# A 17x17 depthwise convolution regrouped from four-row to two-row blocks, with the residual and the tail rearranged

## What was changed

The rows of the image are grouped by two instead of four. A channel's Toeplitz matrix is now 64 x 576 instead of 128 x 640, and partitions 64 to 127 hold the other 32 channels. All of the matrices are 9.4 MB (32 x 128 x 576 x 4 bytes) and have a place each; none is reused. The Toeplitz slice is now the stationary operand (64x64) and x1 the moving one (64x128); four channels use the four 64x64 quarters of the array, with nine shifts each: 16 x 9 x 4 = 576 matmuls instead of 320.

`mixed` puts out two-row blocks: 32 matmuls with 64 stationary and 64 moving columns for each group of two samples, instead of 8 with 128 and 128. VectorE adds it to a second copy of the input (`xadd`, 2 MB) in one instruction of 128x512 where there were two of 128x256. The residual's layer 0 part is computed a second time in the output's layout (four matmuls of 512 columns per group, between steps 4 to 7 of the convolution) and added by VectorE to a third copy of the input (`xres`, 2 MB); the products with `turn` are gone. Banks 4 and 5 are used for it, so step 8 waits for those additions. The block transposes are now one per sample, on contiguous 512-element rows, and alternate with the statistics. GELU reads PSUM itself; the eight ScalarE copies of y are gone. The first Toeplitz load waits for the last `built` matmul.

```diff
-                for gy in range(GY):
-                    last = mm(ps[:, MIXED[b] + gy // 4, P * (gy % 4):P * (gy % 4) + P], u[:, b, P * gy:P * gy + P], wr, start=True, stop=True)
-                    if gy % 4 == 3:
+                wrv = wr.rearrange("p (h f o) -> p f h o", h=BH, f=2)
+                for g in range(GR):
+                    for f in range(2):
+                        last = mm(ps[64 * f:64 * f + 64, MIXED[b] + g // 8, 64 * (g % 8):64 * (g % 8) + 64],
+                                  u[:, b, 64 * g:64 * g + 64], wrv[:, f, :, :], start=True, stop=True)
+                    if g % 8 == 7:
                         last.then_inc(x1_psum, 1)
...
-                for d in range(-DELTA, DELTA + 1):
-                    for ch in range(2):
-                        rows = x1[:, CP * ch + cp, (DELTA + d) * B:(DELTA + d + GY) * B]
-                        t = toep(2 * cp + ch).rearrange("p (x s) -> p x s", s=SLOT)
-                        last = mm(ps[C * ch:C * ch + C, cp // 4, P * (cp % 4):P * (cp % 4) + P], rows,
-                                  t[:, :, JY * (DELTA - d):JY * (DELTA - d) + JY], start=d == -DELTA, stop=d == DELTA)
-                last.then_inc(ch_done, 2)
+            def residual(b):
+
+                for bh in range(BH):
+                    for jy in range(ROWS):
+                        rows = slice(C * bh, C * bh + C)
+                        last = mm(ps[C * jy:C * jy + C, RES_BANK[b] + bh, :], wr[rows, C * bh:C * bh + C],
+                                  u[rows, b, :].rearrange("p (g j x) -> p j g x", j=ROWS, x=N)[:, jy, :, :],
+                                  start=True, stop=True)
+                last.then_inc(res_psum, 1)
+
+            for t in range(STEPS_T):
...
+                if t == 8:
+                    pe.wait_ge(res_ready, 8)
                 for d in range(-DELTA, DELTA + 1):
+                    for r in range(2):
+                        for j in range(2):
+                            rows = slice(64 * r, 64 * r + 64)
+                            last = mm(ps[64 * j:64 * j + 64, 2 * (t // 4) + r, NBG * (t % 4):NBG * (t % 4) + NBG],
+                                      taps(2 * t + j)[rows, 64 * (DELTA - d):64 * (DELTA - d) + 64],
+                                      x1v[rows, 2 * t + j, :, DELTA + d:DELTA + d + GR],
+                                      start=d == -DELTA, stop=d == DELTA, skip_group_check=True)
+                last.then_inc(ch_done, 1)
+                if t in (4, 5, 6, 7):
+                    if t >= 6:
+                        pe.wait_ge(res_ready, 2 * (t - 5))
+                    residual(t - 4)
...
+            for i in range(B):
+                dve.wait_ge(res_psum, i // 2 + 1)
+                tt(xres[:, i, :], xres[:, i, :], ps[:, RES_BANK[i // 2] + i % 2, :], ALU.add).then_inc(res_ready, 1)
...
-            for t in range(8):
-                nc.vector.transpose(dwt[:, :, 16 * t:16 * t + 16].rearrange("p g n -> p n g"),
-                                    dw[:, :, 16 * t:16 * t + 16].rearrange("p c n -> p n c")).then_inc(dwt_ready, 1)
+            def transposed(b):
+                nc.vector.transpose(dwt[:, b, :, :], dw[:, GR * b:GR * b + GR, :]).then_inc(dwt_ready, 1)
...
-            for b in range(B4):
-                stat(b)
+            transposed(0)
+            transposed(1)
+            stat(0)
+            transposed(2)
+            stat(1)
+            transposed(3)
+            stat(2)
+            transposed(4)
+            stat(3)
             gather(0)
+            transposed(5)
             stat(4)
             spread(0)
+            transposed(6)
             stat(5)
             variance(0)
+            transposed(7)
             stat(6)
+            affine(0)
             stat(7)
             gather(1)
-            affine(0)
```

More of the change, by code:

```diff
@@ L51 @@
 PAD = K // 2
-DELTA = PAD // JY
-GYP = GY + 2 * DELTA
-GH = GY // 2
+ROWS = 2
+GR = N // ROWS
+DELTA = PAD // ROWS
+GRP_PAD = GR + 2 * DELTA
 HPIX = PIX // 2
-SLOT = (2 * DELTA + 1) * JY
+SLOT = (2 * DELTA + 1) * ROWS
 TW = N * SLOT
-EDGE = 2 * N - 1
 HID = C // 8
-CP = C // 2
+CH = C // 2
+STEPS_T = C // 4
+NBG = B * GR
 TAPS2 = 64 + TAPS
@@ L67 @@
 GF = GY // 2
-SLOTS1, SLOTS2 = 21, 28
-TGROUP = 7
-TGROUPS = [(i, TGROUP) for i in range(0, SLOTS1 + SLOTS2, TGROUP)] + [(i, 5) for i in range(SLOTS1 + SLOTS2, C, 5)]
+TGROUP = 4
+TGROUPS = range(0, CH, TGROUP)
 def constants():
@@ L146, in constants, with build @@
         "project": project.reshape(P, -1), "expand": expand.reshape(HM, -1),
-        "turn": np.concatenate([
-            np.kron(np.eye(JY), np.eye(N)[::-1]).reshape(P, JY, N).transpose(0, 2, 1).reshape(P, P),
-            np.full((P, P), 1 / P)], 1),
+        "gmean": np.full((P, P), 1 / P),
     }
     return {k: np.ascontiguousarray(v, dtype=np.float32) for k, v in out.items()}
-def build(nc, x, x_turned, weights, consts, out):
+def build(nc, x, x_turned, x_rows, x_out, weights, consts, out):
     ctx = ExitStack()
@@ L164, in build @@
         x0 = sb("x0", [P, GY, COLS])
-        x1 = sb("x1", [P, C, GYP * B])
-        arena = sb("arena", [P, 18432])
-        toep1 = sb("toep1", [P, SLOTS1, TW])
+        x1 = sb("x1", [P, CH, B * GRP_PAD])
+        x1v = x1[:, :, :].rearrange("p c (b g) -> p c b g", b=B)
+        xadd = sb("xadd", [P, 2, B, CH * (GR // 2)])
+        xres = sb("xres", [P, B, HPIX])
+        arena = sb("arena", [P, 11776])
+        toep1 = sb("toep1", [P, CH // 2 * TW])
         ops2 = arena[:, 0:8192].rearrange("p (g b n) -> p g b n", g=GY, b=B)
         hop = arena[:, 8192:8192 + 4 * B * HM].rearrange("p (q b m n) -> p q b m n", q=2, b=B, m=2)
-        opc_rows = arena[:, 12288:14336].rearrange("p (x n) -> p x n", x=XH)
+        opc_rows = toep1[:, 0:2048].rearrange("p (x n) -> p x n", x=XH)
         opc = opc_rows[0:OPK]
-        proj = arena[:, 14336:15360].rearrange("p (g q n) -> p g q n", g=GF, q=2)
-        mixc_rows = arena[:, 15360:15360 + GRP // 2 * JY * COEF].rearrange("p (g n) -> p g n", g=GRP // 2)
+        proj = toep1[:, 2048:3072].rearrange("p (g q n) -> p g q n", g=GF, q=2)
+        mixc_rows = toep1[:, 3072:3072 + GRP // 2 * JY * COEF].rearrange("p (g n) -> p g n", g=GRP // 2)
         mixc = mixc_rows[0:TAPS2]
-        toep2 = arena[:, 0:SLOTS2 * TW].rearrange("p (c n) -> p c n", c=SLOTS2)
+        taps1 = toep1[:, :].rearrange("p (c n) -> p c n", c=CH // 2)
+        taps2 = arena[:, 0:CH // 2 * TW].rearrange("p (c n) -> p c n", c=CH // 2)
         nat = sb("nat", [P, B4 * PIX])
         u = nat[:, :].rearrange("p (b n) -> p b n", b=B4)
[L179 to L182, removed]
+        dw = x0[:, :, :].rearrange("p g n -> p (g n)").rearrange("p (n c) -> p n c", c=CH)
+        dwt = xadd[:, :, :, :].rearrange("p k b n -> p (k b n)").rearrange("p (b g x) -> p b g x", b=B, g=GR)
+        y = nat[:, :].rearrange("p (b n) -> p b n", b=B)
         xr = nat[:, 0:GF * COLS].rearrange("p (g n) -> p g n", g=GF)
@@ L199, in build @@
         w2, b1 = net2[:, 0:3 * TAPS2].rearrange("p (j k) -> p j k", j=3), net2[:, 3 * TAPS2:]
-        tables = sb("tables", [P, 2 * P])
-        turn, gmean = tables[:, 0:P], tables[:, P:2 * P]
+        gmean = sb("gmean", [P, P])[:, :]
         tail = sb("tail", [P, 3 * P + HID + 4])
@@ L230, in build @@
         t_in = [sem(f"t_in{g}") for g in range(len(TGROUPS))]
+        in_add, in_res = sem("in_add"), sem("in_res")
         out_done = sem("out_done")
@@ L247, in build @@
         x1_psum, x1_ready = sem("x1_psum"), sem("x1_ready")
-        ch_done, dw_ready, dwt_ready = sem("ch_done"), sem("dw_ready"), sem("dwt_ready")
-        y_psum, y_saved, y_stat = sem("y_psum"), sem("y_saved"), sem("y_stat")
+        ch_done, dw_act, dw_dve, dwt_ready = sem("ch_done"), sem("dw_act"), sem("dw_dve"), sem("dwt_ready")
+        y_psum, y_stat = sem("y_psum"), sem("y_stat")
         gm_in, gm_out, ve_ready, rstd_ready, affine_ready = (
@@ L254, in build @@
         bias_ready = sem("bias_ready")
-        res_psum, res_saved, out_ready = sem("res_psum"), sem("res_saved"), sem("out_ready")
+        res_psum, res_ready, out_ready = sem("res_psum"), sem("res_ready"), sem("out_ready")
         block = ctx.enter_context(nc.Block())
         SMALL = [(early, consts["early"]), (net1, weights["net1"]), (net2, weights["net2"])]
-        TAIL = [(expand, consts["expand"]), (tables, consts["turn"]), (tail, weights["tail"])]
+        TAIL = [(expand, consts["expand"]), (gmean, consts["gmean"]), (tail, weights["tail"])]
         def flat(t):
             a = t[:]
+            if len(a.shape) == 2:
+                return a
             if len(a.shape) == 3:
@@ L266, in flat, with taps @@
             return a.rearrange("p a b c -> p (a b c)") if len(a.shape) == 4 else a
[L268 to L275, removed]
+        def taps(c):
+            return taps1[:, c, :] if c < CH // 2 else taps2[:, c - CH // 2, :]
         NAT = [6, 0, 4, 0]
         MIXED = [2, 6, 2, 4]
-        FEW = CP // 8
-        EARLY = 2
-        EARLY_BANK = [4, 5]
```

(141 more changed lines are left out.)

7 lines of the change are left out of this document (removed).

## What the kernel has to compute

```python
# layer 0: a 7x7 filter made per sample, applied in the spectrum, then a channel mix wr
x = ifft2(einsum('bchw,oc->bohw', filtered_spectrum, wr)).real + x
# layer 1
y = depthwise_conv(x, dw_w)                  # 17x17, 64 channels, padding 8
y = einsum('oc,nchw->nohw', pw_w, y)         # 64x64
y = (y - mean) * rsqrt(var + 1e-5)           # over (c, h, w) of each sample
y = gelu(y * gamma + beta)
g = sigmoid(silu(mean_hw(y) @ fc1.T + fc1_b) @ fc2.T + fc2_b)
out = x + y * g[:, :, None, None]
```

## The kernel as it stood

| | |
|---|---|
| measured time | 136.43 us (136.03 to 138.83) |
| the profiled execution's own time | 136.54 us |
| its span | 134.8 us |
| TensorE busy / its weight loads | 117.3 us (87%) / 96.8 us (72%) |
| VectorE, ScalarE, GpSimd busy | 58.7, 40.2, 17.8 us |
| mean granted clock of TensorE | 0.953 |
| HBM read / written | 26.91 MB / 2.10 MB |

### Its profile

One profiled execution on the slowest core, in us unless ns is written; L12 is line 12 of the kernel. 1 busy time (PEld: TensorE's weight loads), 2 busy tenths in 40 slices (PEclk: granted clock), 3 DMA queues, 4 the chain that ended last, 5 costly groups with the idle time before them and its releaser, 6 DMA issues.

```text
span 134.8 us, 3167 instructions
## 1 busy us (share of the span) xinstructions
PE 117.3 (87%) x1396; PEld 96.8 (72%) x1396; DVE 58.7 (44%) x155; ACT 40.2 (30%) x94; POOL 17.8 (13%) x14
## 2 busy tenths in 40 slices
PE   7998499999789999999899999999969666898830
PEld 7724432464479989898899999999959655696720
DVE  0002998359990225272900000000000998982882
ACT  3002005528996111011001110111011300777930
POOL 8922970005000000000000000000000000033000
PEclk9999955999999999999999999999999999999965
DMA  4999999999000000000999999999910000000367
GB/s 121 364 403 413 375 396 426 426 425 433 37 2 0 5 0 0 5 0 21 362 431 420 431 420 426 411 429 423 388 47 0 0 5 0 0 0 0 140 223 265
DMA packets 5373, 29.21 MB, mean 217 GB/s; under 512 B 736, under 2 KB 1280, under 8 KB 3952
## 3 DMA queue, kind: packets, MB, share of 16 engines
q1 hardware_dynamic: 5024, 28.85, 53.0%
q10 hardware_dynamic: 336, 0.16, 0.6%
HBM read 26.91 MB, written 2.10 MB: 215 GB/s over the span
## 4 chain that ended last, share of the span: by engine, by line
PE 41%; DMA 23%; DVE 20%; issue 5%; ACT 3%; SPq 3%; POOLq 1%; POOL 1%; DVEq 1%; ACTq 0%
DMA toep<-w_toep 18%; PE ps L781 9%; PE ps L651 7%; DVE toep L552 6%; PE ps L744 6%; PE ps L735 6%; PE ps L756 5%; DMA nat<-x_turned 5%; DVE arena L309 5%; PE ps L720 4%; SPq L317 3%; DVE st L557 3%; ACT toep L417 2%; PE ps L707 2%; DVE arena L303 2%
## 5 line engine op out<-in xcount | busy, mean ns | idle before, releaser
L552 DVE STREAM_TRANSPOSE toep<-nat 128x512 f32<-128x512 f32 x8 | 8.7, 1190 | 36.4 <-ACT nat L404 36.4
L781 PE MATMUL ps<-toep,x 128*64 128x128 f32 x360 | 21.3, 273 | 1.6 <-DMA toep<-w_toep 1.1
L781 PEld LDWEIGHTS ps<-toep,x 128*64 128x64 f32 x360 | 20.7, 137 | 2.0 <-DMA toep<-w_toep 1.4
L781 PE MATMUL ps<-arena,x 128*64 128x128 f32 x280 | 16.5, 273 | 0.0
L781 PEld LDWEIGHTS ps<-arena,x 128*64 128x64 f32 x280 | 16.4, 137 | 0.0
L404 ACT COPY nat<-ps 128x512 f32<-128x512 f32 x8 | 4.7, 587 | 35.8 <-PE ps L781 35.8
L355 POOL TENSOR_TENSOR gn<-gn,half 128x4 f32<-128x4 f32 x2 | 2.0, 1013 | 88.0 <-DVE gn L577 88.0
L799 PE MATMUL ps<-toep,tail 128*128 128x192 f32 (+2 forms) x44 | 8.0, 330 | 3.7 <-DVE toep L552 3.7
L651 PE MATMUL ps<-x,arena 128*64 128x512 f32 x16 | 10.5, 803 | 0.0
L707 PE MATMUL ps<-coef,arena 116*128 116x288 f32 x32 | 9.0, 421 | 1.6 <-DVE arena L309 1.6
L651 PE MATMUL ps<-nat,arena 128*64 128x512 f32 x16 | 10.4, 802 | 0.0
(11 more groups left out here) (113 smaller groups left out, 149.3 us busy)
## 6 DMA issues: line engine op xcount, KB each, us to landing
arena<-w_toep SPq DMA_DIRECT2D x4, 2240.0 KB, 16.2
toep<-w_toep SPq DMA_DIRECT2D x3, 2240.0 KB, 21.1
toep<-w_toep SPq DMA_DIRECT2D x3, 1600.0 KB, 23.4
x<-x_pix SPq DMA_DIRECT2D x8, 256.0 KB, 4.8
out<-toep SPq DMA_DIRECT2D x8, 256.0 KB, 2.2
nat<-x_turned SPq DMA_DIRECT2D x2, 512.0 KB, 7.3
arena<-c_ops SPq DMA_DIRECT2D x1, 1024.0 KB, 11.1
arena<-c_project SPq DMA_DIRECT2D x1, 512.0 KB, 8.4
```

What stands on the lines that cost most here:

```text
L552: nc.vector.transpose(dwt[:, :, 16 * t:16 * t + 16].rearrange("p g n -> p n g"), dw[:, :, 16 * t:16 * t + 16].rearrange("p c n -> p n c")) ...
L781: last = mm(ps[C * ch:C * ch + C, cp // 4, P * (cp % 4):P * (cp % 4) + P], rows, t[:, :, JY * (DELTA - d):JY * (DELTA - d) + JY], start=d ...
```

## Timing with the edit

New time over old: 1.077, so slower.

The changed kernel took 146.93 us (median of 4 runs, 146.52 to 148.34), the kernel before 136.77 us beside it; the ratio is 1.077, with a 95% interval of 1.071 to 1.084. The prediction said 137.3 us with a range of 131.5 to 143; the measured time lies above that range.

A forecast was written before the change was run, and what follows sets the result against it. TensorE was taken to bound the kernel from 63 to 103.5 us, then VectorE to the first GELU, then ScalarE. Terms -4.2 + 3.6 + 1.6 + 3.5 - 3.6 = +0.9 gave 137.3 us, range 131.5 to 143.

The forecast's parts named there:

- The slower way that it named: Whole kernel: `mixed` pays 57 ns a record and block transposes stay at 1.08 us, giving about 144 us.
- Step 1: Convolution: 64x64 matmuls with 128 moving columns cost 28 ns a record, 1152 records 32.3 us against 36.5, -4.2 us.
- Step 2: Convolution: TensorE bounds it, the Toeplitz stream costs only about 1 us, so less traffic brings little.
- Step 3: Convolution: residual's 16 matmuls at about 0.9 us per group, +3.6 us; step 8's wait for VectorE's last two additions, +1.6.
- Step 4: `mixed`: 256 records instead of 64, between no extra cost at 28 ns each and +7 at 57; +3.5 us taken.
- Step 5: Tail up to first GELU: fewer transposes before the first gather (1.5 us) and contiguous, shorter ones (3.4 us); -3.6 us taken.
- Step 6: First GELU to the end: ScalarE's eight GELUs, at about 1 us each, stay as they are; no change.

## Looking back

### Why the prediction was wrong

**The main cause.** The kernel lost 5.9 us in the convolution stage and 4.9 us between the first GELU and the end. Three things account for most of it, each shown by a run that took it away from the 146.93 us: the second half of the Toeplitz load lies over the first steps of the convolution and holds back TensorE's instructions (request moved behind five steps: 141.3 us; load left out: 140.1 us); the residual's matmuls and the wait for their additions now stand in TensorE's stream in the busiest stage (left out: 139.9 us); and samples 0 and 7 share a PSUM bank that is only freed by the first GELU (sample 0 copied out: 141.9 us). Without all three the kernel took 133.3 us, less than the 136.5 us of the kernel before, though that kernel leaves out work that the changed one needs. None of the three alone is the whole loss. The prediction had priced the residual (+5.2); its error is the instruction gaps and the wait behind the first GELU, both at nothing in its sum. The slower way that it named, expensive matmuls in `mixed` and slow transposes, did not come.

**Step 1, the new shape costs 28 ns a record, 1152 records 32.3 us: right.** Undisturbed, 576 records took 16.7 us, 29 ns each, and with residual and load gone the whole stage was 32.9 us. The price was read from 32 filler records of the same 64x64 shape at the start of the kernel before. The Trainium skill, "TensorEngine Tiling (Array Packing)", Key Properties, states that different tiles can load weights and multiply in parallel. This trace agrees: with 128 moving columns four quarters took 29 ns a record where two halves took 57.

**Step 2, "Less traffic therefore brings little", the Toeplitz stream costs about 1 us: this step failed.** The sum gave the stream no cost at all in the new kernel. What mattered was not how many bytes move but when, and that TensorE's instructions also come by DMA, in blocks of 256. The kernel before used up a block in about 7 us (128 matmul records and as many weight loads at 57 ns a pair), and behind 420 GB/s of data its blocks started 6 to 7.5 us apart (at 71, 78, 85, 92 and 98 us) without such a gap. At 29 ns a pair a block lasts 3.8 us. Behind the bulk load of the changed kernel blocks started at 61, 70 and 76 us, and TensorE stood for 0.89 and 2.68 us. Without the load the stage was 4.6 us shorter, with the request moved behind five steps 4.4 us, and the blocks then started every 3.5 to 3.9 us. In two more traces with the same gaps the granted clock fell to 0.50 right behind the second one, and 128 records took 5.1 and 5.4 us instead of 3.8. The Trainium skill, "Runtime: NRT & Kernel Launch", Instruction fetch mechanics, states that the instruction store is refilled in blocks of 16 KiB, 256 instructions, by a DMA queue of its own; the trace agrees, 2 blocks make 0.03 MB, and the gaps are 128 records with 128 weight loads apart. It also has the fetch hidden by the rate at which instructions are issued; here, behind 420 GB/s of data, it was not, and the measurement decides. That the blocks queue up behind the data's packets is the reading that fits every trace here; the queues' insides were not seen.

**Step 3, residual +3.6 and a wait of +1.6: right.** Its four groups took 3.7 us and the wait 1.46 us, 5.2 in all; with the residual left out the stage was 5.7 us shorter.

**Step 4, `mixed` +3.5, halfway between 28 and 57 ns a record: mis-sized.** Its 256 records took 31 ns each, 7.9 us where the 64 had taken 7.15: +0.8. So 64-column weight loads do not cost 57 ns a record; the convolution before moved twice as many columns per record, which is the likelier reason for its 57 ns (no run varies it alone). This error of 2.7 us hid a part of the others.

**Step 5, the tail -3.6 up to the first GELU: mis-sized, it was -2.1.** The contiguous transposes did become short, 0.64 us instead of 1.08. The other part of the step, three transposes fewer ahead of the first GELU, was wrong: only five stand before the first gather, but the other three stand between it and the first GELU, and a single statistics instruction moved behind. VectorE's work from the end of the convolution to the first GELU fell from 15.3 to 11.7 us, 3.6 less as forecast, but its idle time rose from 1.6 to 3.1 us: 0.6 before the first statistics, and 0.8 and 1.5 for the small matmuls of the group mean and variance. The last of these waits stands behind the seventh pointwise product, which took 1.77 us as the clock fell; in four other runs, where it took 1.1 us at full clock, the stretch was 14.1 to 14.2 us instead of 14.8.

**Step 6, "From the first GELU on ScalarE's eight, at about 1 us each, stay as they are": this step failed, by 4.9 us.** ScalarE's own work did stay: 0.77 us for a GELU. What was not followed is the wait of TensorE in front of the last product. The eight copies of y that the change removed had freed the shared bank early; without them sample 7 waits for the first GELU, its statistics wait 3.07 us, VectorE in its fixed order holds the first samples' gate back behind them, and the fourth GELU waits for that gate (132.53 us, where the third had ended at 128.1). The second normalisation came 7.5 us after the first GELU; with the copy of sample 0 put back it came after 4.6 us where the product still ran at full clock, and after 5.5 us where it ran at half clock (in the run with all three causes taken away). So the bank is worth 2.0 us. The clock is the second part: with fillers that held it, and the bank as it is, the normalisation came after 6.2 us, 1.4 less. The granted clock was 1.00 up to 128 us in the kernel before; in the changed one it was 1.00 up to 121 us, 0.69 from 121 to 124 and 0.50, the 1.2 GHz level, from there on. The six residual products with `turn` had kept TensorE busy in the tail before; that their removal let the clock fall is what the fillers suggest, but no run put them back. The copy, with the product at full clock, still left 1.9 of the 4.9 us. Small matmuls at half clock are one part of them (0.56 us against 0.39 for the one of the group mean). The new order is the likely rest: in the kernel before the last statistics ended 1.0 us ahead of the first GELU, in the changed one, even with the copy, they start beside it (126.55 against 126.49), as VectorE now prepares the first GELU before them. No run puts the old order back, so that part is not shown.

**The sum.** From the forecast to the measured span the convolution stage missed by 4.9 us (5.9 against +1.0), the stretch before it by -1.9, the tail up to the first GELU by 1.5 and the rest by 4.9: 9.4 us in all.

### What to carry to other kernels

When matmuls get smaller and more numerous, count the time that 256 instructions last on TensorE and look at what the DMA queues carry at that moment: a bulk load that was harmless beside long matmuls can starve short ones, and asking for it a few microseconds later can win much of the loss back (5.6 of 10.2 us here). The later request together with the copy of sample 0, which would keep all of the work, was not run. A copy out of PSUM that looks like overhead may be what frees a bank: before it is removed, look for the instruction that waits for that bank and see whom it will wait for instead. And work that sits in an engine's idle time costs little there, and perhaps even holds the clock, while the same work in the busiest stage costs all of its length (5.7 us here).

### What the runs showed of the hardware that was not expected

- Instruction blocks of 16 KB started 6 to 7.5 us apart behind 420 GB/s of data, and 3.5 to 3.9 us apart without it. TensorE at 29 ns a record uses one in 3.8 us and stood 3.6 us in sum.
- Right behind such a gap of 2.7 to 3.0 us the granted clock fell to 0.50 in two of four traces, and the next 128 records took 5.1 and 5.4 us instead of 3.8.
- The same 4.7 MB load, asked for while long matmuls (0.86 us for eight records) were mixed in, cost at most 0.2 us of gaps.
- Block transposes of 128x512 float32: 1.08 us each with strides on both sides, 0.64 us contiguous.
- In the tail, with less work on TensorE, the granted clock fell at 122 us instead of 129. The product of 512 columns took 1.1 us at 1.00 and 2.1 us at 0.50, and fillers that came after the clock had fallen (2.5 us for ten records) cost more than they gave: 15.0 us from the second normalisation to the end instead of 11.7.
